# Expert loop of an attention and mixture-of-experts layer: longer hand-overs between the engines, PE's steps in reverse order, row loads of two blocks

**Profiler page.** The page is one execution under the profiler, slowest core; times in us unless marked ns, Lnnn a source line. Parts: engine busy times, 40 slices in busy tenths (PEclk is TensorE's granted clock), DMA queues, the critical chain, the costliest instruction groups (busy, mean ns, idle before and its releaser), DMA issues. The chain is left out here.

```text
span 1295.9 us, 26903 instructions
## 1 busy us (share of the span) xinstructions
PE 1090.5 (84%) x7746; PEld 830.4 (64%) x7746; DVE 714.2 (55%) x2210; ACT 679.0 (52%) x1650; POOL 729.0 (56%) x978
## 2 busy tenths in 40 slices
PE   3799999989999899899998430599989999999962
PEld 2566666666656566666665220499888888888850
DVE  2466666767757557677564223122225666666655
ACT  2366664555656545556554000366666666666630
POOL 3111113855737627557375767377777777777740
PEclk8699998999999979999898555699999999999985
DMA  2568766821212203212132963567668999998734
GB/s 88 180 204 278 237 200 202 275 86 54 96 49 95 91 22 104 85 51 98 37 108 73 331 233 110 169 215 219 211 228 314 332 335 340 322 327 286 240 112 170
DMA packets 144735, 233.45 MB, mean 180 GB/s; under 512 B 19831, under 2 KB 122438, under 8 KB 139216
## 3 DMA queue, kind: packets, MB, share of 16 engines
q1 hardware_dynamic: 69776, 101.07, 24.4%
q0 software_dynamic: 27648, 69.28, 14.7%
q10 hardware_dynamic: 47168, 61.35, 14.6%
HBM read 107.32 MB, written 132.66 MB: 185 GB/s over the span
## 5 line engine op out<-in xcount | busy, mean ns | idle before, releaser
L1276 POOL DMA_INDIRECT res_d<-y,dst_i x320 | 318.7, 996 | 124.5 <-issue 84.4
L795 DVE TENSOR_REDUCE nmax<-ps 128x1 f32<-128x512 f32 (+3 forms) x448 | 226.3, 532 | 148.1 <-PE ps L456 146.1
L406 POOL DMA_INDIRECT rows_d<-pay,slot_i x256 | 257.5, 1006 | 72.5 <-issue 72.3
L665 ACT ACTIVATE wgu_s<-ps 128x512 f32<-128x512 f32 x320 | 191.8, 600 | 175.5 <-PE ps L497 172.4
L454 PE MATMUL ps<-kT,qT 96*128 96x512 f32 (+3 forms) x512 | 195.0, 425 | 10.1 <-DVE nmax L795 9.3
L495 PE MATMUL ps<-qT,kT 128*128 128x512 f32 (+3 forms) x512 | 190.4, 417 | 0.9 <-ACT qT L678 0.9
L1216 PE MATMUL psB<-wgu_s,xT 128*128 x1280 | 171.1, 277 | 0.0
L1234 PE MATMUL psD<-wdp_s,innerT 128*128 x640 | 165.5, 382 | 0.0
L1216 PEld LDWEIGHTS psB<-wgu_s,xT 128*128 128x128 f32 x1280 | 157.2, 194 | 0.5 <-issue 0.4
L454 PEld LDWEIGHTS ps<-kT,qT 96*128 96x128 f32 x512 | 106.4, 208 | 53.3 <-DVE nmax L795 32.8
L1108 ACT COPY xT<-psA 128x512 f32<-128x512 f32 x160 | 94.0, 588 | 79.2 <-PE psA L1205 73.8
(11 more groups left out here) (177 smaller groups left out, 1698.5 us busy)
## 6 DMA issues: line engine op xcount, KB each, us to landing
rows_d<-blank ACTq DMA_DIRECT2D x8, 5440.0 KB, 19.0
xg<-rows_d SPq DMA_DIRECT2D x320, 136.0 KB
yk<-res_d SPq DMA_DIRECT2D x32, 1024.0 KB
wgu_s<-wgu_in ACTq DMA_DIRECT2D x8, 1024.0 KB, 12.1
x_d<-x SPq DMA_DIRECT2D x32, 192.5 KB, 3.2
xs<-x_d SPq DMA_DIRECT2D x32, 192.5 KB
res_d<-y,dst_i POOLq DMA_INDIRECT x320
wgu_s<-x_in SPq DMA_DIRECT2D x32, 128.0 KB, 2.7
```

Source lines behind the costliest of these rows:

```text
L406: pool.indirect_dma_start(rows_d, bass.IndirectOffsetOnAxis(ap=slot_i[par][:, t, k:k + 1], axis=0), pay[par][:, t, :], None).then_inc(s_sc ...
L665: act.activation(pexp[p % 4][:, s, :], ps2[:, (5 * p + s) % 2, :], ACT.Exp, scale=HEAD_D ** -0.5).then_inc(s_exp, 1)
L795: return dve.tensor_reduce(nmax[u][:, tile, heads[0]:heads[-1] + 1], src, AX.X, ALU.max, negate=True)
L1276: pool.indirect_dma_start(res_d, bass.IndirectOffsetOnAxis(ap=dst_i[:, j % G:j % G + 1], axis=0), y[:, j % Y, :], None, bounds_check=ROUTE ...
```

**Starting point.**

| | before |
|---|---|
| median of 3 executions | 1303.24 us (1302.03 to 1305.51) |
| profiled execution, own time / span | 1297.65 us / 1295.9 us |
| PE busy, share of the span | 84% |
| VectorE / ScalarE / GpSimd busy | 55% / 52% / 56% |
| PE's share of the chain that ended last | 25% |

**Computes.**

```python
# x: 8 x 512 tokens of 256; E = 64 experts, I = 64, TOP_K = 8, SI = 64
logits = x @ gate_w.T
topv, topi = jax.lax.top_k(logits, TOP_K)
rw = softmax(topv)
W = zeros((N, E)).at[arange(N)[:, None], topi].set(rw)
gu = einsum('nh,eih->nei', x, gu_w)
gate, up = gu[..., :I], gu[..., I:]
inter_w = silu(gate) * up * W[:, :, None]
out = einsum('nei,ehi->nh', inter_w, dp_w)
sh_out = (silu(x @ sh_gate_w.T) * (x @ sh_up_w.T)) @ sh_down_w.T
out = out + sigmoid(x @ sh_gate1_w.T) * sh_out
```

**Modification.** In the expert loop the gate/up product moves from one to two steps behind the row transpose, the inner transpose from two to four, the down product from three to six. PE and ScalarE go through a step's work from the oldest pair to the newest. `xT`, `inner` and `innerT` have three buffers in place of two, `psC` two banks, which also hold the shared expert's products (`psS` is gone), and the ring of results has 10 blocks in place of 12. Some waits of PE are dropped. One DMA loads two blocks of rows. The shared expert's product is added after the eight adds (`mix`, a step of its own), and the closing sums of the tiles begin later; the last batch but one has them three steps apart in place of two. PE waits for `mix` at the start of the step after it.

```diff
-            G, R, Y = 16, 4, 12
+            G, R, Y, A = 16, 4, 10, 3
+            GATE, TURN, DOWN = 2, 4, 6
...
-            psC = ps("psC", [P, SEQ])
-            psS = ps("psS", [P, SEQ])
+            psC = ps("psC", [P, 2, SEQ])
...
-            STEPS = PAIRS + 4
-            LOADED_BEFORE, SUMMED_AFTER, SUM_STEPS = 20, 9, 4
+            STEPS = PAIRS + DOWN + 1
+            LOADED_BEFORE, SUMMED_AFTER = 26, 12
+            SUM_STEPS, TURN_SHARED, DOWN_SHARED, MIX = 4, 2, 4, 5
...
-                return 4 if tile // TILES == BATCH - 2 else 8
+                return 6 if tile // TILES == BATCH - 2 else 8
...
-            late_sums = [tile for tile in range(ALL_TILES) if sum_step(tile) + SUM_STEPS >= STEPS]
+            late_sums = [tile for tile in range(ALL_TILES) if sum_step(tile) + MIX >= STEPS]
...
-                for j in range(BLOCKS):
+                for i in range(PAIRS):
+                    j = 2 * i
                     if j >= G:
-                        sp.wait_ge(e_a_ps, (j - G) // 2 + 1)
+                        sp.wait_ge(e_a_ps, i - G // 2 + 1)
                         sp.wait_ge(e_pick, (j - G) // R + 1)
-                    sp.dma_start(xg[:, j % G, :], rows_v[j]).then_inc(e_x[j % G], 16)
+                    sp.dma_start(xg[:, j % G:j % G + 2, :], rows_v[i]).then_inc(e_x[i % (G // 2)], 16)
...
                 def mix(tile):
                     u = tile % 2
-                    dve.wait_ge(c_acc[u], TOP * (tile // 2) + TOP - 1)
+                    dve.wait_ge(c_acc[u], TOP * (tile // 2 + 1))
                     dve.wait_ge(c_y_ps, tile + 1)
-                    dve.tensor_tensor(acc[:, u], psS[:, P:P + D], acc[:, u], ALU.add).then_inc(c_mix, 1)
+
+                    step = STEPS if tile in late_sums else sum_step(tile) + DOWN_SHARED
+                    dve.wait_ge(e_c, min(PAIRS, step - TURN + 1))
+                    if tile >= 2:
+                        dve.wait_ge(c_out[u], 16 * (tile // 2))
+                    dve.tensor_tensor(fin[:, u], psC[:, shared_bank[tile], 2 * P:2 * P + D], acc[:, u],
+                                      ALU.add).then_inc(c_mix, 1)
...
                 for i in range(STEPS):
-                    if 0 <= i - 1 < PAIRS:
-                        gated(i - 1)
+                    if 0 <= i - GATE < PAIRS:
+                        gated(i - GATE)
                     if i % 2 == 1 and (i + 1) * 2 < BLOCKS:
                         pick((i + 1) // 2)
                         destine((i + 1) // 2)
                     for tile, s in tile_at(i):
                         if s == 0:
                             shared(tile)
-                        add(tile, 2 * s)
-                        if s == SUM_STEPS - 1:
+                        if s < SUM_STEPS:
+                            add(tile, 2 * s)
+                            add(tile, 2 * s + 1)
+                        if s == MIX:
                             mix(tile)
-                        add(tile, 2 * s + 1)
...
                 for i in range(STEPS):
                     if i % 2 == 0 and i < PAIRS:
                         load_offsets(2 * i)
+                    if 0 <= i - DOWN < PAIRS:
+                        down(i - DOWN)
+                    for tile, s in tile_at(i):
+                        if s == DOWN_SHARED:
+                            pe.wait_ge(c_t, tile + 1)
+                    for tile, s in tile_at(i - 1):
+                        if s == MIX:
+                            pe.wait_ge(c_mix, tile + 1)
+                    for tile, s in tile_at(i):
+                        if s == TURN_SHARED:
+                            turn_shared(tile)
+                        if s == DOWN_SHARED:
+                            down_shared(tile)
+                    if 0 <= i - TURN < PAIRS:
+                        turn_inner(i - TURN)
+                    if 0 <= i - GATE < PAIRS:
+                        gate_up(i - GATE)
                     if i < PAIRS:
                         turn_x(i)
-                    if 0 <= i - 1 < PAIRS:
-                        gate_up(i - 1)
-                    if 0 <= i - 2 < PAIRS:
-                        turn_inner(i - 2)
-                    if 0 <= i - 3 < PAIRS:
-                        down(i - 3)
-                    for tile, s in tile_at(i):
-                        if s == 1:
-                            turn_shared(tile)
-                        if s == 2:
-                            down_shared(tile)
```

More of the change, by code:

```diff
@@ L915, in build @@
             xg = sb("xg", [P, G, ROW], F32)
-            xT = sb("xT", [P, 2, 2, KC, P], F32)
-            inner = sb("inner", [P, 2, 2, P], F32)
-            innerT = sb("innerT", [P, 2, 2, P], F32)
+            xT = sb("xT", [P, A, 2, KC, P], F32)
+            inner = sb("inner", [P, A, 2, P], F32)
+            innerT = sb("innerT", [P, A, 2, P], F32)
             y = sb("y", [P, Y, D], F32)
@@ L940, in build @@
                  "dst_ready shared_tanh shared_gate sh_ready shT_psum shT_ready shared_psum shared_added").split()]
-            e_x = [sem(f"xg_in{k}") for k in range(G)]
+            e_x = [sem(f"xg_in{k}") for k in range(G // 2)]
             e_out = [sem(f"y_out{k}") for k in range(Y)]
@@ L946, in build @@
             out_v = out.rearrange("b (t p) h -> (b t) p h", p=P)
-            rows_v = rows_d.rearrange("(j p) r -> j p r", p=P)
+            rows_v = rows_d.rearrange("(i b p) r -> i p b r", p=P, b=2)
             res_v = res_d.rearrange("(t p k) h -> t p (k h)", p=P, k=TOP)
-            STEPS = PAIRS + 4
-            LOADED_BEFORE, SUMMED_AFTER, SUM_STEPS = 20, 9, 4
+            STEPS = PAIRS + DOWN + 1
+            LOADED_BEFORE, SUMMED_AFTER = 26, 12
+            SUM_STEPS, TURN_SHARED, DOWN_SHARED, MIX = 4, 2, 4, 5
             def complete(tile):
@@ L968, in sum_step @@
                 return (complete(tile) + every(tile) * (tile % TILES)) // 2 + SUMMED_AFTER
-            late_sums = [tile for tile in range(ALL_TILES) if sum_step(tile) + SUM_STEPS >= STEPS]
+            late_sums = [tile for tile in range(ALL_TILES) if sum_step(tile) + MIX >= STEPS]
             def tile_at(step):
                 return [(tile, step - sum_step(tile)) for tile in range(ALL_TILES)
-                        if tile not in late_sums and 0 <= step - sum_step(tile) < SUM_STEPS]
+                        if tile not in late_sums and 0 <= step - sum_step(tile) <= MIX]
+            shared_bank = [(sum_step(tile) if tile not in late_sums else tile) % 2 for tile in range(ALL_TILES)]
             block = ctx.enter_context(nc.Block())
@@ L993, in _ @@
                 tile = 0
-                for j in range(BLOCKS):
+                for i in range(PAIRS):
+                    j = 2 * i
                     if j >= G:
-                        sp.wait_ge(e_a_ps, (j - G) // 2 + 1)
+                        sp.wait_ge(e_a_ps, i - G // 2 + 1)
                         sp.wait_ge(e_pick, (j - G) // R + 1)
-                    sp.dma_start(xg[:, j % G, :], rows_v[j]).then_inc(e_x[j % G], 16)
-                    while tile < ALL_TILES and load_turn(tile) <= j:
+                    sp.dma_start(xg[:, j % G:j % G + 2, :], rows_v[i]).then_inc(e_x[i % (G // 2)], 16)
+                    while tile < ALL_TILES and load_turn(tile) <= j + 1:
                         load_tile(tile)
@@ L1017, in pick @@
                     m, k = q % (G // R), q * R % G
-                    for r in range(R):
-                        dve.wait_ge(e_x[k + r], 16 * (q * R // G + 1))
+                    for r in range(0, R, 2):
+                        dve.wait_ge(e_x[(k + r) // 2], 16 * (q * R // G + 1))
                     own = owner[:, q * R:q * R + R].unsqueeze(2).to_broadcast([P, R, TOP])
@@ L1041, in gated @@
                     dve.wait_ge(e_sg, i + 1)
+                    a = i % A
                     up = psB[:, i % 2, 0:2 * GU].rearrange("p (b u i) -> p b u i", b=2, u=2)[:, :, 1, :]
-                    dve.tensor_tensor(inner[:, i % 2, :, 0:INNER], inner[:, i % 2, :, 0:INNER], up, ALU.mult).then_inc(e_in, 1)
+                    dve.tensor_tensor(inner[:, a, :, 0:INNER], inner[:, a, :, 0:INNER], up, ALU.mult).then_inc(e_in, 1)
                 def shared(tile):
@@ L1056, in add @@
                 def add(tile, k):
-                    u, last = tile % 2, k == TOP - 1
+                    u = tile % 2
                     if k == 0:
@@ L1061, in add @@
                         dve.wait_ge(c_acc[u], TOP * (tile // 2) + k)
[L1062 to L1065, removed]
                     at = tile * TOP + k
-                    dve.scalar_tensor_tensor(out=(fin if last else acc)[:, u], in0=yk[:, u, k],
-                                             scalar=rw_all[:, at:at + 1],
+                    dve.scalar_tensor_tensor(out=acc[:, u], in0=yk[:, u, k], scalar=rw_all[:, at:at + 1],
                                              in1=xs[:, u, 0:D] if k == 0 else acc[:, u],
@@ L1095, in _ @@
                     for k in range(TOP):
-                        if k == TOP - 1:
```

(93 more changed lines are left out.)

**After the run.**

| | before | after |
|---|---|---|
| median | 1303.01 us (10 runs) | 1466.66 us (10 runs, 1463.07 to 1473.03) |
| profiled execution, own time / span | 1297.65 / 1295.9 us | 1462.86 / 1461.1 us |
| GpSimd's first store to the end of its last | 836.0 to 1266.5, 430.5 us | 837.9 to 1432.5, 594.6 us |
| PE busy, share of the span | 84% | 77% |

What follows compares the result with a forecast made beforehand. GpSimd's stores were taken as the limit before, the ring of 16 destinations as closing a slower loop after: 25 x 3.1 = 78 us, plus 3 fill, less 10 at the end, about 70 us more, 1372 us, range 1300 to 1425.

Steps and rivals of the forecast that it cites:

- GpSimd is the limit, PE needs 2.41 us for a pair, and shorter hand-overs win at most 19 us: Expert loop: GpSimd's stores take 2.58 us per pair; 320 stores take 430.5 us against a floor of 411 us.
- The ring that is not moved closes a loop of four pairs, through the destinations, two adds, the gating, the mix and PE: Expert loop: VectorE waits for pair 2q-7's stores, PE then for the mix; about 13.4 us against 10.3 us.
- A loop takes about 13.4 us: Four pairs: PE 4.9, y's copy and hand-overs 0.85, to second store 1.3, landing 4.4, VectorE 0.2, 1.0, 0.3, 0.4 us.
- Some 25 loops: Expert loop: some 25 loops of four pairs, each 3.1 us over GpSimd's pace, cost 78 us.
- The longer fill adds 3 us, the end returns 10: Around the expert loop: a longer fill costs 3 us; wider spacing of the last tiles returns about 10 us.
- The rival: Expert loop: sooner landings finish the mix before PE asks, GpSimd's floor rules, 1290 us; chance of faster 0.20.

**Why the prediction was wrong in size.**

The main cause of the measured outcome: the change let the pairs run three steps further ahead, but left the ring of destinations at 16 blocks. VectorE writes the q-th four destinations in step 2q-1. It therefore waited there for the stores of a pair whose down product PE issues only in that step; behind this wait, in VectorE's fixed order, stood the mix for which PE waits two steps on. A closed loop of 17.8 us for four pairs took the place of the 10.3 us that GpSimd's stores need. With the ring doubled and all else as changed, 1466.66 us became 1293.84 us; with the ring left alone and the destinations written one step later, behind the mix, 1304.65 us.

- "GpSimd is the limit, PE needs 2.41 us for a pair, and shorter hand-overs win at most 19 us": held in part. With the ring doubled, the changed kernel came to 0.9925 (0.9902 to 0.9949) of the kernel before, and the run of stores became 12 us shorter, so the bound of 19 us held. But where tiles are summed, PE was the limit rather than GpSimd; the rows are below. Doubling the ring in the kernel before gave 0.9951 (0.9929 to 0.9974), so even the small gain may come from the ring for the larger part.
- "The ring that is not moved closes a loop of four pairs, through the destinations, two adds, the gating, the mix and PE": held, step by step, in the chain that ended last.
- "A loop takes about 13.4 us": this is the step that failed, and it put 1372 us in place of 1466.66. (The forecast's terms add up to 71 us, that is 1374.) A loop took 16.97 us in one round followed through the trace and 17.8 us in the mean; of that round's 3.6 us more, three terms hold nearly all. PE, from its restart to the end of the waited-for pair's down product, took 6.5 us where 4.9 had been summed, about two steps of 2.41 us at full pace: its first products behind the pause ran at half pace, the eight gate and up matmuls in 1.71 us and not 0.89. From there to that pair's first store it took 1.6 us where 0.85 had been summed: GpSimd, at rest, had begun with the pair ahead only 0.83 us after y's copy, and was still storing it. Landing, with the end of the wait, took 5.5 us where one landing of 4.4 us had been taken. VectorE took 2.05 us where 1.9 had been summed. So PE and GpSimd had been summed at full pace, which the loop itself rules out, and the landing came from the wrong stretch. Why the mean round is 0.8 us longer than this one is open.
- "Some 25 loops": nearly right, 22 full rounds between 997 and 1389 us. They cost 165 us; at the forecast 3.1 us more than GpSimd's pace each, they would have cost 68 us.
- "The longer fill adds 3 us, the end returns 10": the first store came 2 us later than before. The end's return can't be told apart inside a loss of 164 us.
- The rival, that the mix would be done before PE asks for it and GpSimd's floor give 1290 us, describes the time of the kernel with the ring doubled (1293.84 us), not the change as made. The sooner landings that it counted on did not come.

On the limit: in the kernel before, PE transposes the shared expert's gated rows (L1242) once in four pairs, and two such transposes are 10.54 us apart.

```profile
1005.01 0.27 PE L1242 MATMUL psS<-cst,sh 128*64 128x128 f32 x1
...
1015.55 0.27 PE L1242 MATMUL psS<-cst,sh 128*64 128x128 f32 x1
```

That is four pairs at 2.41 us and the shared expert's products, which the 2.41 us left out; eight stores at 1.29 us need 10.3 us. PE was busy 200.0 of the 200 us from 1000 on, and the chain that ended last runs there through PE alone:

```profile
by line: PE psB L1216 33.9%; PE psD L1234 32.8%; PE psA L1205 18.1%; PE psC L1225 8.3%; PE psS L1246 6.0%; PE psS L1242 1.0%
```

PE's rows of the kernel with the ring doubled are as full, at 76 and 77 stores in 100 us. Some 25 such rounds at 10.54 in place of 10.3 us add, as an estimate, 6 us to the floor of 411 us for the stores; with the ring doubled their run took 418.5 us.

On the clock: the granted clock was 1.00 from 850 to 960 us and 0.86 from 997 to 1390 us, and the eight gate and up matmuls behind a pause of 4.9 us ran at half the pace. The Trainium skill, "TensorE: Matmul & The Clock Gate", section "What's actually happening", has two levels, 1.2 and 2.4 GHz; the ratio of 1.71 to 0.89 us, 1.92, agrees with a step between them.

On the landing: the 4.4 us had been read at 912 us, ahead of the first load of a tile (960 us). Where tiles are summed, the kernel before already had longer landings. From 1000 to 1200 us the 20 waits of its destinations ended 5.2 to 6.6 us after the issue of the store waited for; one such store, and the destinations that waited for it:

```profile
1100.58 0.98 POOL L1276 DMA_INDIRECT res_d<-y,dst_i  x1 [0.30 <-issue]
...
1106.72 0.17 DVE L1037 TENSOR_SCALAR dst_i<-picked 128x4 int32<-128x4 f32 x1 [0.85 <-DMA res_d<-y,dst_i]
```

Over the changed kernel's whole trace, a store's issue to its landing took 2.1, 3.9 and 7.6 us as least, median and longest. The Trainium skill, "DMA: Bandwidth & Descriptors", section "Anatomy of one DMA — SWDGE (gpsimd) path", gives a fixed cost of about 2.0 us, most of it the receipt of the write; that is near the least of them and not near the median.

**What to carry to other kernels.**

When a pipeline is made deeper, every ring that spans the moved stages has to grow with it: for each, compare the step at which a slot is written anew with the step at which its last user starts. A wait on such a ring costs little in an engine with time to spare, unless work that PE or the storing engine needs stands behind it in the same queue; then a longer ring or a later place in the order takes the loss away. To size a loop of dependences, take its durations from rows in which the engines start from rest, and from the stretch in which the loop will run, not from rows at full pace elsewhere.

**What the runs showed of the hardware.**

Stores landed later where tiles are summed, and a lighter mean traffic did not bring them sooner. In the changed kernel, from 850 to 960 us, at a DMA share of 0.71, destinations were written 2.5 to 4.5 us after the issue of the store waited for; from 997 us on, where the loop runs, at 0.54, the waits ended 5.4 to 6.6 us after it. The kernel before, in 1000 to 1200 us at shares of 0.98 and 0.91, had 5.2 to 6.6 us: about the same under much heavier traffic. In the changed kernel's order of time a load of 1 MB was issued 2.5 us ahead of the store in each of the two rounds shown below (SyncE's queue for the loads, GpSimd's rows for the stores):

```profile
1149.49 0.33 SPq L993 DMA_DIRECT2D yk<-res_d  x1
...
1151.99 0.98 POOL L1285 DMA_INDIRECT res_d<-y,dst_i  x1 [0.30 <-issue]
...
1166.45 0.33 SPq L993 DMA_DIRECT2D yk<-res_d  x1
...
1168.96 0.99 POOL L1285 DMA_INDIRECT res_d<-y,dst_i  x1 [0.30 <-issue]
```

The mean share of a stretch hides that the two meet in these rounds. That this load delays the landing is likely but was not tried.
